# Neighborhood attention with mixture of experts: values stored by column modulo 4, token pairs on a partition, W1 by partition

### What is the reference?

```python
q = x @ wq.T + bq;  k = x @ wk.T + bk;  v = x @ wv.T + bv
k_unf = _unfold(k)          # 7x7 window of every token, zero padded
v_unf = _unfold(v)
logits = jnp.einsum('ndhw,ndkhw->nkhw', q, k_unf) * scale
attn = jax.nn.softmax(logits, axis=1)
out = jnp.einsum('nkhw,ndkhw->ndhw', attn, v_unf)
...
probs = jax.nn.softmax(xf @ gate_w + gate_b, axis=-1)
top2_vals, top2_idx = jax.lax.top_k(probs, 2)
h = jax.nn.gelu(xf @ w1 + bb1, approximate=False)   # for each expert
acc + we[:, None] * (h @ w2 + bb2)
...
x = x + conv(_ln_c(x));  t = t + ffn(_ln_t(t))
```

### What was edited?

Values in DRAM: a padded image row is now stored as four sequences, one for each column modulo 4 (`VI` = 16 entries each), so that the same column of all 14 tiles lies together. A window load takes ten rows of 14 KB (one column of the window, ten image rows) where it took 140 rows of 1 KB (one row of the window, ten columns, 14 tiles). The order of the 100 keys is turned from row-major to column-major, in `v_win`, in the mask and in the key operand of the scores. Two neighbouring tokens lie on one partition, where a partition held tokens t and t+112: input, residual and output rows are 2 KB instead of 1 KB, transposed tokens are written to every second PSUM element, and the stationary operands of the value, gate and output projections read every second token. W1 is laid out by partition by the host (rows of 4 KB instead of 2 KB), and two neighbouring slots are loaded on a partition (2176 B instead of 1088 B). `numbers` follows the new order of the tokens.

```diff
--- before.py
+++ after.py
@@ -121,13 +121,16 @@
                 totals[id(s)] = total
             return s
 
-        v_pad = nc.dram_tensor("v_pad", [FLAT, C], F32).ap()
+        VI = NT + 2
+        VROW = QS * VI
+        VROWS = NIMG * (H + HALO) + HALO
+        v_pad = nc.dram_tensor("v_pad", [VROWS, QS, VI, C], F32).ap()
         NS = slots_of_expert(NTOK)
         NU = pairs_in_all(NTOK, E)
         slots = nc.dram_tensor("slots", [E * NS + PAIR, ROW], F32).ap()
         x_tok = x.rearrange("n h w c -> (n h w) c")
 
-        HID = W1.shape[2]
+        HID = W1.shape[2] // G
         HC = HID // P
         table = sb("table", [1, 2, NU], mybir.dt.int32)
         base_sb = sb("base_sb", [P, 1, E])
@@ -213,7 +216,7 @@
         xn2T = sb("xn2T", [P, G, BT])
 
         ps_qk = psum("ps_qk", [P, G, BT])
-        ps_tr = ps_qk[:].rearrange("p g (h t) -> p g h t", h=2)
+        ps_tr = ps_qk[:].rearrange("p g (t h) -> p g h t", h=2)
         ps_vy = psum("ps_vy", [P, 2, C])
         ps_rk = ps_vy[:, 0, 0:3 * E]
         ps_s = [psum(f"ps_s{i}", [P, UNITS[0], KK]) for i in range(2)]
@@ -424,14 +427,14 @@
             sp.dma_start(low_in[:], lower).then_inc(weights_loaded, 16)
             sp.dma_start(own_sb[:], own).then_inc(weights_loaded, 16)
             sp.dma_start(id_sb[:], ident).then_inc(weights_loaded, 16)
-            n_vz = 16 * (2 + NIMG + 1)
+            n_vz = 16 * (4 + NIMG + 1)
 
             def load_second(e, done):
                 sp.dma_start(staged(e).rearrange("p (g n) -> p g n", g=HC),
                              W2[e].rearrange("(g p) n -> p g n", p=P)).then_inc(done, 16)
 
             def band_tokens(t, at):
-                return bass.AP(t.tensor, at, [[C, HT], [HT * C, 2], [1, C]])
+                return bass.AP(t.tensor, at, [[2 * C, HT], [C, 2], [1, C]])
 
             def body(j):
                 b = j.at(4)
@@ -444,15 +447,16 @@
                     for count in due(zeros_made, 1, sp):
                         sp.wait_ge(zeros_made, count)
                     vt = v_pad.tensor
-                    n0 = PROWS // 2
-                    sp.dma_start(bass.AP(vt, 0, [[PW * C, n0], [1, HALO * C]]), zero_sb[0:n0, :]).then_inc(v_pads_stored, 16)
-                    sp.dma_start(bass.AP(vt, n0 * PW * C, [[PW * C, PROWS + 1 - n0], [1, HALO * C]]),
-                                 zero_sb[0:PROWS + 1 - n0, :]).then_inc(v_pads_stored, 16)
-                    for count in due(v_pads_stored, 32, sp):
+                    n0 = VROWS // 2
+                    for lo, hi in ((0, n0), (n0, VROWS)):
+                        for at in (VI * C, (VI - 1) * C):
+                            sp.dma_start(bass.AP(vt, lo * VROW * C + at, [[VROW * C, hi - lo], [VI * C, HALO], [1, C]]),
+                                         zero_sb[0:hi - lo, :].rearrange("p (a c) -> p a c", a=HALO)).then_inc(v_pads_stored, 16)
+                    for count in due(v_pads_stored, 64, sp):
                         sp.wait_ge(v_pads_stored, count)
                     for n in range(NIMG + 1):
-                        sp.dma_start(bass.AP(vt, n * (H + HALO) * PW * C, [[HALO * C, PW], [1, HALO * C]]),
-                                     zero_sb[0:PW, :]).then_inc(v_pads_stored, 16)
+                        sp.dma_start(bass.AP(vt, n * (H + HALO) * VROW * C, [[HALO * C, VROW], [1, HALO * C]]),
+                                     zero_sb[0:VROW, :]).then_inc(v_pads_stored, 16)
                     sp.dma_start(out[NTOK:NTOK + PAIR].rearrange("(h p) c -> p h c", p=P),
                                  zero_sb[:, 0:2 * C].rearrange("p (h c) -> p h c", h=2)).then_inc(dummy_rows_stored, 16)
                     sp.dma_start(slots[E * NS:E * NS + PAIR], dummy).then_inc(dummy_rows_stored, 16)
@@ -475,12 +479,11 @@
                 if b.inside:
                     for count in due(v_kept, b.lin(1, 1), sp):
                         sp.wait_ge(v_kept, count)
-                    v_at = (b.row(NB) + HALO) * (PW * C)
-                    for h in range(2):
-                        for r in range(2):
-                            sp.dma_start(
-                                bass.AP(v_pad.tensor, v_at + ((2 * h + r) * PW + HALO) * C, [[C, W], [1, C]]),
-                                v_sb[r * W:(r + 1) * W, b.parity, h, :]).then_inc(v_stored[b.parity], 16)
+                    v_at = (b.row(NB) + HALO) * (VROW * C) + C
+                    for r in range(ROWS):
+                        sp.dma_start(
+                            bass.AP(v_pad.tensor, v_at + r * VROW * C, [[C, NT], [2 * VI * C, 2], [VI * C, 2], [1, C]]),
+                            v_sb[r * W // 2:(r + 1) * W // 2, b.parity]).then_inc(v_stored[b.parity], 16)
                 b = j.at(1)
                 if b.inside:
                     if j.static and j.c == -1:
@@ -492,10 +495,11 @@
                         sp.wait_ge(v_stored[j.parity], count)
                     for count in due(values_weighted, j.lin(BATS), sp):
                         sp.wait_ge(values_weighted, count)
-                    w_at = b.row(NB) * (PW * C)
-                    for r in range(KS):
-                        sp.dma_start(v_win[KS * r:KS * r + KS, b.parity],
-                                     bass.AP(v_pad.tensor, w_at + r * PW * C, [[C, KS], [QS * C, NT], [1, C]])
+                    w_at = b.row(NB) * (VROW * C)
+                    for c in range(KS):
+                        sp.dma_start(v_win[KS * c:KS * c + KS, b.parity],
+                                     bass.AP(v_pad.tensor, w_at + ((c + 1) % QS * VI + (c + 1) // QS) * C,
+                                             [[VROW * C, KS], [C, NT], [1, C]])
                                      ).then_inc(v_window_loaded[b.parity], 16)
 
             run(sp, body)
@@ -529,7 +533,7 @@
                         sp.wait_ge(slot_numbers_kept, count)
                     first = nc.values_load(table[0:1, 1, bass.ds(n.lin(1), 1)], engines=[mybir.EngineType.SP], min_val=0,
                                            max_val=E * NS, skip_runtime_bounds_check_because="the table is clamped to it")
-                    sp.dma_start(f_x[:, n.slot(4)], bass.AP(slots.tensor, first * ROW, [[ROW, P], [P * ROW, 2], [1, ROW]])
+                    sp.dma_start(f_x[:, n.slot(4)], bass.AP(slots.tensor, first * ROW, [[2 * ROW, P], [ROW, 2], [1, ROW]])
                                  ).then_inc(slots_loaded[n.slot(4)], 16)
 
                 n = i.at(3)
@@ -538,7 +542,7 @@
                         sp.wait_ge(hidden_made, count)
                     e = nc.values_load(table[0:1, 0, bass.ds(n.lin(1), 1)], engines=[mybir.EngineType.SP], min_val=0,
                                        max_val=E - 1, skip_runtime_bounds_check_because="the table is clamped to it")
-                    sp.dma_start(f_w1[:, n.slot(4)], bass.AP(W1.tensor, e * (G * P * HID), [[HID, P], [P * HID, G], [1, HID]])
+                    sp.dma_start(f_w1[:, n.slot(4)], bass.AP(W1.tensor, e * (P * G * HID), [[G * HID, P], [HID, G], [1, HID]])
                                  ).then_inc(first_weights_loaded[n.slot(4)], 16)
 
             run(sp, ffn, **PAIRS)
@@ -598,7 +602,7 @@
                         for u in range(UNITS[k // G]):
                             pair = U0[k // G] + u
                             for t in range(2):
-                                keys = bass.AP(k_pad[:].tensor, row + (g * KFLAT + 2 * QS * pair + QS * t), [[G * KFLAT, P], [PW, KS], [1, KS]])
+                                keys = bass.AP(k_pad[:].tensor, row + (g * KFLAT + 2 * QS * pair + QS * t), [[G * KFLAT, P], [1, KS], [PW, KS]])
                                 qs = q_bd[:, j.parity, g, 2 * pair + t].rearrange("p h q -> p (h q)")
                                 mm = pe.matmul(ps_s[k % 2][HG * QQ * t:HG * QQ * (t + 1), u], qs, keys, start=False, stop=(u == UNITS[k // G] - 1))
                         mm.then_inc(scores_made, 1)
@@ -660,7 +664,7 @@
                         for h in range(2):
                             parts = [(x_, w, c) for c in range(G) for x_, w in ((0, 0), (0, 1), (1, 0))]
                             for at, (x_, w, c) in enumerate(parts):
-                                mm = pe.matmul(ps_vy[0:HT, h, :], x_hl[x_][:, c, HT * h:HT * h + HT], wv[w][:, c, :],
+                                mm = pe.matmul(ps_vy[0:HT, h, :], x_hl[x_][:, c, :].rearrange("p (t h) -> p h t", h=2)[:, h], wv[w][:, c, :],
                                                start=(at == 0), stop=(at == len(parts) - 1))
                         mm.then_inc(v_made, 1)
                     if k == 3 and o.inside:
@@ -684,7 +688,7 @@
                             pe.wait_ge(v_kept, count)
                         for h in range(2):
                             for c in range(G):
-                                mm = pe.matmul(ps_vy[0:HT, h, 0:E], xn2T[:, c, HT * h:HT * h + HT], gw_sb[:, c, :],
```

(12 more changed lines are left out.)

### What did one profiled run look like?

The page is one execution under the profiler, slowest core; times in us unless marked ns, Lnnn a source line. Parts: engine busy times, 40 slices in busy tenths (PEclk is TensorE's granted clock), DMA queues, the critical chain, the costliest instruction groups (busy, mean ns, idle before and its releaser), DMA issues.

```text
span 2205.7 us, 71635 instructions
## 1 busy us (share of the span) xinstructions
PE 1908.8 (87%) x25216; PEld 1636.9 (74%) x25217; DVE 1139.2 (52%) x4030; ACT 927.3 (42%) x3389; POOL 1130.7 (51%) x1166
## 2 busy tenths in 40 slices
PE   2688888888888888888888888829999999999996
PEld 2566777677777776767776777629999999999996
DVE  2245555555555564655555565544444455455443
ACT  1344434444444343444344344324444444444443
POOL 0245555555456554564556555544555555555554
PEclk8688888888888887888888888659999999999998
DMA  2687655666565665556665664546777777777774
GB/s 90 102 140 124 125 126 119 118 117 122 114 118 114 127 116 98 124 120 119 117 117 118 118 131 104 99 158 152 159 164 156 158 162 164 157 162 163 157 162 85
DMA packets 248061, 286.59 MB, mean 130 GB/s; under 512 B 23961, under 2 KB 212697, under 8 KB 247536
## 3 DMA queue, kind: packets, MB, share of 16 engines
q1 hardware_dynamic: 206528, 228.02, 47.5%
q0 software_dynamic: 41280, 55.11, 16.3%
HBM read 200.36 MB, written 85.19 MB: 129 GB/s over the span
## 4 chain that ended last, share of the span: by engine, by line
PE 43%; DMA 21%; issue 18%; DVE 9%; SPq 4%; ACT 2%; POOL 2%; POOLq 1%; DVEq 0%; ACTq 0%
DMA out<-f_y,f_id 17%; PE ps_o L629 8%; PE ps_vy L703 7%; PE ps_s L603 7%; PE ps_vy L663 4%; PE ps_t L613 4%; PE ps_qk L564 4%; PE ps_qk L571 3%; PE ps_vy L687 3%; DVE w L927 2%; POOL out L1280 2%; ACT s_sb L1083 2%; DMA v_win<-v_pad 1%; PE ps_s L594 1%; PE pf_h L730 1%
## 5 line engine op out<-in xcount | busy, mean ns | idle before, releaser
L1280 POOL DMA_INDIRECT out<-f_y,f_id x212 | 346.6, 1635 | 348.8 <-DMA out<-f_y,f_id 272.5
L1208 POOL TENSOR_TENSOR s_sb<-s_sb,rs 128x300 f32<-128x300 f32 x336 | 195.5, 582 | 592.9 <-DVE rs L969 582.1
L1083 ACT ACTIVATE s_sb<-ps_s,mx 128x100 f32<-128x100 f32 x784 | 264.2, 346 | 327.9 <-DVE mx L957 260.1
L730 PE MATMUL pf_h<-f_xT,f_w 128*128 128x256 f32 x1696 | 385.4, 380 | 3.8 <-DMA f_w<-in_W 2.6
L629 PE MATMUL ps_o<-pT,v_win 100*32 100x16 f32 x12544 | 238.6, 194 | 173.0 <-issue 112.0
L629 PEld LDWEIGHTS ps_o<-pT,v_win 100*32 100x32 f32 x12544 | 186.9, 122 | 266.5 <-issue 200.9
L730 PEld LDWEIGHTS pf_h<-f_xT,f_w 128*128 128x128 f32 x1696 | 315.1, 190 | 43.6 <-DMA f_w<-in_W 3.0
L957 DVE TENSOR_REDUCE mx<-ps_s 128x3 f32<-128x300 f32 x336 | 133.5, 397 | 366.3 <-PE ps_s L603 359.7
L1041 DVE CAST f_hh<-f_h 128x512 fp32r<-128x512 f32 x212 | 104.2, 492 | 313.9 <-ACT f_h L1170 290.7
L1170 ACT ACTIVATE f_h<-pf_h,b_sb 128x256 f32<-128x256 f32 x424 | 178.1, 471 | 183.7 <-PE pf_h L730 102.4
L1247 POOL DMA_INDIRECT slots<-xn,pos x224 | 221.0, 987 | 58.0 <-issue 53.2
(11 more groups left out here) (134 smaller groups left out, 3915.2 us busy)
## 6 DMA issues: line engine op xcount, KB each, us to landing
v_win<-v_pad SPq DMA_DIRECT2D x560, 140.0 KB
f_w<-in_W SPq DMA_DIRECT2D x106, 512.0 KB
f_x<-slots SPq DMA_DIRECT2D x106, 272.0 KB
x_in<-in_x SPq DMA_DIRECT2D x56, 224.0 KB, 12.6
v_pad<-v_sb SPq DMA_DIRECT2D x224, 56.0 KB
x_res<-in_x SPq DMA_DIRECT2D x56, 224.0 KB, 6.4
out<-x_sb SPq DMA_DIRECT2D x56, 224.0 KB
slots<-xn,pos POOLq DMA_INDIRECT x224
```

The lines of the kernel that those rows point to most:

```text
L730: mm = pe.matmul(pf_h[2 * n.parity + half][:, k, :], f_w1[:, n.slot(4), c, P * hc:P * hc + P], f_xT[:, n.parity, c, :], start=(c == 0), st ...
L1083: mm = act.activation(s_sb[:, kb, t, :], ps_s[kb % 2][:, t], ACT.Exp, bias=mx[:, kb, t:t + 1], accum_out=sm[:, kb, t:t + 1])
L1208: pool.tensor_tensor(s_sb[:, kb, 0:n, :], s_sb[:, kb, 0:n, :], rs[:, kb, 0:n].unsqueeze(2).broadcast_to([P, n, KK]), ALU.mult).then_inc(pr ...
L1280: pool.indirect_dma_start(out, bass.IndirectOffsetOnAxis(ap=f_id[:, i.slot(4), h, :], axis=0), f_y[:, i.parity, h, :], None, compute_op=AL ...
```

### How fast was the old version?

| | before |
|---|---|
| median of 3 runs | 2209.29 us (2200.99 to 2210.1) |
| the profiled execution: its time, its span | 2207.57 us, 2205.7 us |
| TensorE matmul busy | 1908.8 us (87%), 25216 instructions |
| TensorE weight load busy | 1636.9 us (74%) |
| VectorE / ScalarE / GpSimd busy | 1139.2 / 927.3 / 1130.7 us |
| DMA packets | 248061, 286.59 MB, 212697 of them counted as under 2 KB |
| hardware-issued queue | 206528 packets, 228.02 MB, 47.5% of 16 engines |
| software-issued queue (GpSimd) | 41280 packets, 55.11 MB, 16.3% |
| chain that ended last | PE 43%, DMA 21%, issue 18%, DVE 9% |
| in that chain | adds to the output (L1280) 17%, value matmuls (L629) 8%, output projection (L703) 7%, scores (L603) 7% |

### What happened to the run time?

The edit cost 1.6% of the run time.

| | before | after |
|---|---|---|
| median | 2201.95 us (2195.99 to 2210.1, 10 runs) | 2235.74 us (2223.37 to 2246.6, 10 runs) |
| ratio, 95% interval | | 1.0156 [1.0129, 1.0183] |
| the profiled execution: its time, its span | 2207.57, 2205.7 us | 2240.36, 2238.5 us |
| first value matmul, from the start | 79.98 us | 63.71 us |
| first expert matmul, from the start | 1482.05 us | 1515.14 us |

The change costs 34 us. The start became 16.3 us shorter, the bands 49.4 us longer (33.1 + 16.3), and the expert stage kept its length (the spans differ by 32.8 us).

What follows compares the result with a forecast made beforehand. TensorE, not the lengthened transfers, was taken to bound the kernel: 87% busy in the bands, full in the expert stage. Sum: 2209 - 6 (idle) - 3 (start) + 2 (zero stores) = about 2202 us, range 2160 to 2310.

Steps and rivals of the forecast that it cites:

- term of -6 us: Bands, before the value matmuls: less crowded DMA engines shorten TensorE's 70.5 us of idle without releaser; half of 12 us taken.
- the column read of the keys: Score matmuls in the bands: keys read 59 elements apart instead of in runs of ten; given no term in the sum.
- the start was put at 1 us in all: Start of the kernel: some 3 us gained, about 2 us paid back by larger zero stores.
- the lengthened transfers are not what ends either stage: Band and expert stages: DMA engines 61% busy in bands, TensorE 87%, then full; window waits only 14.8 us.
- the rival at 2325 us: Score matmuls: column reads at half rate add up to 240 us to bands, about half arriving; slower given 0.35.
- the start gives 3 us: Start of the kernel: some 3 us saved, partly paid back by the zero stores.
- the larger zero stores take 2: Zero stores at the start: three separate 1 KB rows for 3 KB rows, twice the bytes, cost about 2 us.
- the strided PSUM writes could add to the loss: Transposes of normalised tokens into every second PSUM element, 48.9 us of 800 us, could add to the slower case.
- strided stationary operands are free: Stationary operands that read every second token: taken to cost nothing.
- the expert stage gives nothing back: Expert stage: TensorE full, period 6.63 us unchanged by longer W1 and slot rows; 106 pairs gain nothing.

### Why the change made the kernel slower, and where the prediction went wrong

The kernel takes 34 us more (1.0156 [1.0129, 1.0183]). The main cause is the storage of the values with its 14 KB window rows, each written to one of ten neighbouring partitions: with the old storage put back (and its zero stores at 60 rows) and all else kept, the changed kernel took 2199.02 us instead of 2235.74, no longer slower than before (0.9978 [0.995, 1.0006]). With the long rows TensorE's own instructions, which come over the same DMA engines, arrive late more often: 39.1 us of such stalls against 15.7 us with the old storage put back, and each long stall also costs clock. A second cost is the key order that was turned with it: reading keys down a column, alone, cost 18.7 us (1.0082 [1.0054, 1.011]). The new storage does not need it, since the changed kernel ran with row keys too when each window load wrote to every tenth partition. Against both costs stands a gain at the start of 13 us.

The prediction forecast a kernel 7 us faster, and the sign was wrong. The step that failed is its term of -6 us, by which longer rows would crowd the DMA engines less and shorten TensorE's waits without a releaser: the long rows lengthened these waits and cost 39 us (0.0178 of 2202). Two more terms were off: the column read of the keys stood in the sum at nothing and cost 18.7 us, and the start was put at 1 us in all and gave 13. The parts in fractions of the time before: keys +0.0082, start -0.0059, long value rows with all else in place +0.0178, and the rest (token pairs, slot pairs, W1 by partition) -0.0045, that is 0.9978 - 1.0023, which makes +0.0156; the last is the difference of three ratios and not distinct from zero.

**That the lengthened transfers are not what ends either stage was right for TensorE's waits for them, and hid the way in which the DMA engines act.** TensorE waited for a window 14.8 us before and 11.6 us after. But the engines also carry the instruction stream of the unrolled bands (170 packets of 16 KB), and TensorE stalls with no releaser when it is late. One such stall in the kernel before, from the chain of waits:

```profile
827.63 0.30 PE ps_vy L663
827.93 4.00 issue
831.93 2.69 PE ps_vy L663 x11
834.62 2.53 PE ps_qk L564 x12
```

and the windows around it (after the first number the columns are busy time of the engines, the clock, the DMA share and GB/s):

```profile
820.00:827.90 7.90, 7.06 (x154) 5.15 (x152) 6.29 (x25) 4.36 (x21) 2.96 (x4) 0.95 0.83 116
827.90:832.00 4.10, 0.10 (x2) 0.07 (x1) 2.37 (x6) 1.05 (x6) 3.39 (x4) 0.87 0.68 128
832.00:837.00 5.00, 5.00 (x24) 4.93 (x24) 0.69 (x1) 0.00 (x0) 0.75 (x1) 0.50 0.11 35
```

That TensorE waits here for its instructions is shown by the packets: in the trace one 16 KB packet of the instruction queue runs from 828.87 to 830.54 us, and TensorE goes on 1.39 us after it. All eight stalls over 1 us between 110 and 1350 us in the kernel before end at the same place of the stream, 193 records of TensorE past a multiple of 256, and 1.39 to 1.85 us after such a packet; there are 256 records of TensorE for each packet. These late instructions sum to 24.1 us before (8), 39.1 us after (16) and 15.7 us (6) in the changed kernel with the old value storage. In the three kernels that write window loads to every tenth partition there is none over 1 us.

The stall is paid twice: 4.00 us of waiting, and then a clock of 0.50 (1.2 of 2.4 GHz) for 5 us, in which twelve projection matmuls took 2.53 us where they take 1.33 us in a band without a stall. A stretch at the low clock comes about once in every band without any stall as well: with short rows written to every tenth partition from 110 to 1350 us there were 52 of them in some 53 bands of 23.3 us. In the kernel before there were 57 in some 51 bands of 24.2 us, and one begins near the end of each of the eight stalls (from 3.8 us before it to 1.3 us behind it).

**That less crowded DMA engines would shorten the waits without a releaser had the wrong sign.** The prediction took longer rows for lighter load. The changed kernel moves half the packets and keeps the engines as busy (share 0.58 in the bands, 0.61 before). Mean times of window packets from the DMA records of the traces, 110 to 1350 us:

| window rows, partitions of one load | bytes of a packet | mean ns | GB/s of one engine |
|---|---|---|---|
| as before: short, ten neighbours | 1024 | 87 | 11.8 |
| short, every tenth | 1024 | 58 | 17.8 |
| as after: long, ten neighbours | 14336 | 1332 | 10.8 |
| long, every tenth | 14336 | 769 | 18.6 |

(The 1024-byte rows include stores of values and loads of tokens.) The length of the rows does nothing for the rate; the partitions that are written together set it, whichever order the rows are read in. The long packets then hold an engine for 1.3 us each. The share of busy engines alone does not tell the two storages apart: from 110 to 1350 us it was 0.60 with the old storage put back and 0.59 with the new one, while the late instructions went from 15.7 to 39.1 us. That an instruction packet is late because it stands behind such long packets is argued from this, and no record shows it waiting there; its own transfer took much the same (1.20 and 1.24 us in the mean). Written to every tenth partition, the same 14 KB rows cost nothing: that kernel, with row keys, took 2135.2 us, against 2153.39 us with short rows to every tenth partition, a difference that the start alone (13 us) nearly covers. So it is not the length by itself but the length at 10.8 GB/s, with the other parts of the change taken to be worth little. The Trainium skill (SBUF - State Buffer, section on the DMA port swizzle) says that four neighbouring partitions share a port and that bandwidth goes by the ports reached. By its table the ten neighbours of a window load reach three ports and ten partitions that lie ten apart reach seven to nine, which is an estimate from that table of the Trainium skill; the rates above agree in direction.

**That keys read down a column run at half rate was held as the rival at 2325 us, and left out of the sum.** The mechanism was right, the sum should have had it, and the size was off. Eight score matmuls took 0.85 us instead of 0.51, a rate of 0.6; the group grew by 114 us over the whole run when the key order alone was turned. The prediction let half of up to 240 us through to the end; only 18.7 us arrived, because TensorE's waits before the value matmuls shrank by 111.6 us at the same time. A slower instruction on an engine with waits in its order first fills these. The Trainium skill (SBUF - State Buffer, note on cachelines) says that an access that goes to a new 16-byte line each time pays; with a stride of 8 bytes the same matmuls took 0.55 us, with 236 bytes 0.85 us, which agrees in direction.

**That the start gives 3 us and the larger zero stores take 2 missed the largest gain.** The prediction weighed rows and bytes. What changed was the number of rows in five stores of zeros, 59 before and 64 after. 59 rows moved at 23 to 27 GB/s and held the queue until 47 us; with 60 rows and nothing else changed the kernel took 2187.98 us (0.9941 [0.9903, 0.9979]).

**That the strided PSUM writes could add to the loss did not come true; that strided stationary operands are free did, near enough.** Four transposes into every second PSUM element took 0.53 us in the chain of waits, as before. Stationary operands with a stride of two tokens loaded in 180 instead of 176 ns (medians of the value projection). Neither is of weight.

**That the expert stage gives nothing back was right.** Its period stayed 6.63 us with TensorE busy in all of 560.00 us, and the stage kept its length within 0.3 us.

What stays open: why the long value rows cost 39 us with token pairs in place and some 12 us without (the two differ by little more than their intervals), and behind what a late instruction packet waits; neither is shown by the records here.

### What carries over to other kernels?

Before rows are made longer, look at what sets the DMA share: here halving the packets left it at 0.58 where it was 0.61, while writing each load to partitions ten apart took it to 0.43 with the same packets and gave 43 us. In an unrolled program the load of the DMA engines counts even where no engine waits for a transfer, since TensorE's instructions come over them and each long stall also costs clock. The share of busy engines is not the whole of it: at 0.60 and 0.59 the late instructions came to 15.7 us with 1 KB rows and to 39.1 us with 14 KB rows at 10.8 GB/s. Late instructions can be told from other stalls by their place in TensorE's stream and by the packet that lands just before they end. A transfer of 59 rows ran at the share of about one engine here: look for issues of 10 us and flat stretches near 27 GB/s, and pad the count to 60 or 64.

### What did the runs show of the hardware that was not expected?

- Window packets of 1 KB and of 14 KB go at nearly the same 11 to 12 GB/s of an engine when ten neighbouring partitions are written, and at 18 to 19 GB/s when every tenth is (87 and 58 ns; 1332 and 769 ns).
- In the kernel before, all eight stalls of TensorE over 1 us with no releaser (110 to 1350 us) were waits for its own instructions: each ended at the same count of its records within 256, 1.39 to 1.85 us after a 16 KB packet of the instruction queue had landed.
- A stall of TensorE of 4.00 us was followed by 5 us at a granted clock of 0.50, with TensorE busy all the while.
- Issuing a window load to every tenth partition costs SyncE more, 749 ns (median) instead of 354 ns; the kernel was 43 us faster all the same.
- fp32 transposes written to every second PSUM element are as fast as dense ones (four in 0.53 us both ways). The Trainium skill (SBUF - State Buffer, note on cachelines) says that non-contiguous PSUM patterns slow matmuls much; for this pattern the measurement decides.
